# Dummy matmuls of the last phase: 20 in front of the last transposes and 16 at the end out, 10 behind the last values item in

## The chip, the cores and the metric

One Trainium2 chip, all 8 cores, one launch. The 16 images are dealt out two to a core; the cores exchange nothing. The metric is the device time of the slowest core in microseconds (us), the median of several runs.

## The reference, cut to what matters

Three layers on 16 images of 1024 tokens with 64 channels: a group-normalised attention over all tokens, a causal attention, and a mixture of 32 experts that picks tokens (each expert its 8 best of an image). What the change lies in is the end of the second and the third layer:

```python
t = t + attn(ln(t))                       # causal attention, softmax over keys
u = ln(t)
probs = softmax(u @ gate_w.T + gate_b, axis=tokens)
vals, idx = top_k(probs, 8)               # per expert and image
pooled = sum_k u[idx] * vals
out = gelu([pooled, 1] @ w1) @ w2         # per expert, with a row of ones for the bias
t = t + scatter_add(idx, out * vals)
```

## The kernel before, in words

A core holds its two images (n = 0, 1) on chip from start to end. There are six attention phases (L59): the first layer's two images, then the second layer's two images, each in two halves a = 0, 1 of the query tiles. In a phase TensorE (PE) makes scores, ScalarE (ACT) their exponentials, and PE the "values items", which sum up the values weighted by the exponentials in the PSUM bank `values_out`.

The order on each engine is written out by hand. Every engine walks through the same numbered slots (L914 for PE); tables say which slot a score, a values item (L142), a side job (`SIDES`, L99) or a block of dummies (`FILL`, L172) is in, and `LATER` (L114) moves a side job for one engine alone. Within a slot PE does scores, values items, pieces of the maxima, side jobs, and last a block of dummies. After the slots comes a tail in straight order (L931 to L989).

A **dummy** is a matmul of the zeroed bf16 tile `warm` (128x128) with itself into a bank that nobody reads then. `keep_warm` (L853) writes them into `values_out`, `fill` (L858) in these slots into the third bank of `maxima_in`. Dummies are in PE's queue like any other matmul: they delay what stands behind them, and start only when what stands ahead has been issued.

The end of PE's slots, in its order, all for image 1:

- slot 980: the last values item (L849). ACT then copies `values_out` to `out_raw` (L1097), and PE waits for that copy before it goes on, as the entry `("f2.rs1", 1)` stands in `WARM` with count 0 (L922 to L925: the wait is there for any entry, whatever its count).
- slot 983: row sums of the exponentials (L736). Slot 986: the output product (L758). VectorE (DVE) scales its result and adds it to the residual (L1342, L1348).
- slot 989: the transposes of half 0, `moe.tr0` (L766); ACT copies them to `ut` (L1057). Slot 992: the gate logits of half 0, `moe.lg0` (L774); ACT writes `logits` with the bias (L994 by L1062).
- meanwhile DVE, POOL and ACT normalise half 1 (L1354 to L1369, L1167, L589).
- slot 995: 20 dummies (`WARM["moe.tr1", 1]`, L856), then the transposes of half 1, `moe.tr1`. They wait for the normalised half 1 (L764) and, as `fin_ps` is written anew, for the logits of half 0 to be copied out (L762). Slot 998: the gate logits of half 1, `moe.lg1` (L774), then ACT's copy and DVE's maximum (L1374).
- slot 1012: 16 dummies (`FILL[1012]`, L867).
- the tail: token sums of the last four tiles (L871), 35 dummies (`WARM["turn"]`), then the transposes of the gates (L938), which wait for a chain over ACT and DVE from the last logits (L1464 to L1474); the bias product of the experts (L943), the pooled products (L949), the two expert products (L960, L977), 13 dummies, and the scatter product (L986), whose results are stored by SP and ACT.

```python
    "start": 36, "project": 23, ("f2.rs1", 1): 0, ("f2.out1", 1): 0, ("moe.tr1", 1): 20, ("moe.lg1", 1): 0,
FILL = {53: 14, 1012: 16}
```

Of the kernel before, what the change touches and what calls it, by code (L numbers as in the profile page):

```python
# [74 lines left out]
def units_of(d):  # L75
# [89 lines left out]
HIDDEN_SLOT = 1015  # L165

WARM = {
    "start": 36, "project": 23, ("f2.rs1", 1): 0, ("f2.out1", 1): 0, ("moe.tr1", 1): 20, ("moe.lg1", 1): 0,
    "turn": 35, "hidden": 0, "sums": 13,
}  # L170

FILL = {53: 14, 1012: 16}  # L172

ROWS_BY_VECTOR = [("r1b", 0), ("r2b", 0), ("r2b", 1), ("r1a", 1), ("r1b", 1)]

# [140 lines left out]
def build_layers(nc, ctx, x, x_t, out, by_channel, bo, gate_b, image_mask, b1_rows, b2_rows, w1, w2, shape_masks,  # L316
# [333 lines left out]
    def _(pe):  # L650
# [207 lines left out]
        def fill(count, slot):  # L858

            early = slot < VALUE_SLOTS[0][0]  # L860
            if early:
                pe.wait_ge(proj_low[1], 1)
            else:
                pe.wait_ge(maxima_taken, done("maxima_taken", 2, B - 1, len(PIECES_2) - 1))
            spare = values_out[:, 0:P] if early else maxima_in[:, NM - 1, 0:P]
            for _ in range(count):
                pe.matmul(spare, warm[:, :], warm[:, :], start=True, stop=True)  # L867
# [46 lines left out]
        for slot in range(SLOTS):  # L914
# [6 lines left out]
            for name, n in sides("pe", slot):  # L921
# [4 lines left out]
                side(name, n)  # L926
            if slot in FILL:
                fill(FILL[slot], slot)

# [636 lines left out]
```

## Time and profile before

| | |
|---|---|
| median of 3 runs | 158.51 us (158.25 to 159.03) |
| the profiled execution | 159.12 us |
| its slowest core, first to last instruction | 157.3 us (core 2; the eight lie between 153.1 and 157.3) |
| PE busy on that core | 138.9 us (88%) |
| DVE, ACT, POOL busy | 99.8, 68.1, 52.7 us |
| PE's share of the chain that ended last | 66% |

Times within the execution are us from the start of the core's own span. A granted clock of 1.00 is TensorE's full 2.4 GHz and 0.50 its lower level of 1.2 GHz; no other level stands in these rows, and a value between is a mean over a stretch in which it changed. "PE" rows are matmuls, "PEld" their weight loads, which run beside them. A matmul's end is modelled, so the last one of a group reads somewhat long. The idle time in brackets is that of the engine just before the group, with what ended it.

### The profile page before, as it was taken

What the parts mean: (1) busy time and instruction counts of PE and PEld (TensorE: products, weight loads), DVE (VectorE), ACT (ScalarE), POOL (GpSimd) and SP (SyncE); (2) the same over time, 40 slices, a digit from 0 to 9 for tenths busy, and PEclk for the clock granted to TensorE, in tenths of its full rate; (3) what the DMA queues carried; (4) which work ended last, traced back from release to release, by engine and by line L of the source; (5) the groups of instructions that cost most, each with busy time, mean ns of one, the idle gap of its engine ahead of it and who ended that gap; (6) DMA issues with size and microseconds to landing.
All of it is one profiled execution on the core that took longest, in us unless ns stands there. A gap on an engine that the chain in (4) does not pass through costs nothing.

```text
span 157.3 us, 2778 instructions; the slowest of 8 cores (153.1 to 157.3 us)
## 1 busy us (share of the span) xinstructions
PE 138.9 (88%) x995; PEld 83.8 (53%) x995; DVE 99.8 (63%) x286; ACT 68.1 (43%) x134; POOL 52.7 (33%) x54
## 2 busy tenths in 40 slices
PE   7579969789999999999998879999999778889891
PEld 7557537445453362344373436744664354488691
DVE  0666696999997449845689835789537563086011
ACT  2736226544444154496335593354464223244200
POOL 6052910051664702566920500823522318000000
PEclk9965556999999999999999999999999955799999
DMA  4899981000000000000000000000000000000004
GB/s 89 218 286 292 317 271 48 0 0 0 0 0 4 0 2 0 0 0 4 0 0 0 2 0 4 2 0 4 0 0 0 4 0 2 0 0 0 4 6 133
DMA packets 3344, 6.66 MB, mean 42 GB/s; under 512 B 762, under 2 KB 2554, under 8 KB 3074
## 3 DMA queue, kind: packets, MB, share of 16 engines
q1 hardware_dynamic: 2178, 5.77, 11.8%
q10 hardware_dynamic: 1152, 0.71, 2.0%
q8 instruction: 8, 0.13, 0.4%
q14 instruction: 6, 0.05, 0.1%
HBM read 5.95 MB, written 0.52 MB: 41 GB/s over the span
## 4 chain that ended last, share of the span: by engine, by line
PE 66%; DVE 15%; ACT 10%; issue 3%; DMA 3%; POOL 1%; ACTq 0%; DVEq 0%; POOLq 0%
PE values_out L849 15%; PE scores L828 8%; PE maxima_in L802 7%; DVE maxima L1406 6%; PE scores L830 6%; ACT probs L1088 4%; PE proj_ps L758 4%; PE maxima_in L774 3%; DMA xt<-in_x_t 3%; PE fin_ps L736 3%; PE values_out L856 2%; PE fin_ps L766 2%; PE fin_ps L781 2%; PE proj_ps L977 1%; PE scores L960 1%
## 5 line engine op out<-in xcount | busy, mean ns | idle before, releaser
L1088 ACT ACTIVATE probs<-scores 128x512 f32<-128x512 f32 (+3 forms) x62 | 31.1, 517 | 31.9 <-PE scores L830 29.1
L1406 DVE TENSOR_REDUCE maxima<-maxima_in 128x1 f32<-128x512 f32 (+3 forms) x62 | 34.2, 580 | 9.4 <-PE maxima_in L802 8.8
L565 POOL TENSOR_TENSOR prob_sum<-prob_sum,probs 128x1024 f32<-128x1024 f32 (+2 forms) x11 | 22.3, 2024 | 19.0 <-ACT probs L1088 9.8
L828 PE MATMUL scores<-queries_lo,keys_hi 72*128 72x512 f32 (+3 forms) x62 | 26.1, 421 | 1.9 <-ACT probs L1088 1.3
L802 PE MATMUL maxima_in<-keys,queries 128*128 128x512 f32 (+3 forms) x62 | 24.5, 437 | 1.6 <-DVE maxima L1406 1.5
L830 PE MATMUL scores<-queries,keys 128*128 128x512 f32 (+3 forms) x62 | 22.5, 364 | 0.0
L828 PEld LDWEIGHTS scores<-queries_lo,keys_hi 72*128 72x128 f32 x62 | 12.0, 193 | 14.0 <-ACT probs L1088 10.1
L849 PE MATMUL values_out<-probs,x_sb 128*64 128x512 f32 x64 | 17.0, 616 | 0.5 <-ACT probs L1088 0.3
L802 PEld LDWEIGHTS maxima_in<-keys,queries 128*128 128x128 f32 x62 | 12.4, 212 | 8.7 <-issue 6.7
L1167 POOL TENSOR_TENSOR ln_rstd<-ln_var,minus_half 128x4 f32<-128x4 f32 (+1 forms) x6 | 8.6, 1430 | 25.0 <-DVE ln_var L1361 17.9
L849 PE MATMUL values_out<-probs,normed 128*64 128x512 f32 (+3 forms) x60 | 12.0, 453 | 0.5 <-ACT probs L1088 0.3
L830 PEld LDWEIGHTS scores<-queries,keys 128*128 128x128 f32 x62 | 12.0, 193 | 0.7
L856 PE MATMUL values_out<-warm 128*128 128x128 bf16 x127 | 10.8, 261 | 1.0 <-DVE warm L1408 1.0
L856 PEld LDWEIGHTS values_out<-warm 128*128 128x128 bf16 x127 | 10.0, 121 | 2.6 <-issue 1.5
L1097 ACT COPY out_raw<-values_out 128x512 f32<-128x512 f32 x6 | 3.5, 586 | 9.4 <-PE values_out L849 9.4
L1179 POOL TENSOR_TENSOR x_bias<-x_sb,bias_full 128x512 f32<-128x512 f32 x2 | 2.6, 1279 | 13.2 <-DVE bias_full L1306 13.2
L774 PE MATMUL maxima_in<-ut,gate_rows 64*128 64x512 f32 x8 | 5.4, 758 | 1.7 <-ACT ut L1057 1.5
L1398 DVE TENSOR_TENSOR queries_lo<-fin_ps,block_rows_sb 8x512 fp32r<-8x512 f32 x6 | 4.1, 689 | 3.9 <-PE fin_ps L781 3.8
L849 PEld LDWEIGHTS values_out<-probs,x_sb 128*64 128x64 f32 x64 | 3.3, 135 | 5.8 <-issue 3.6
L1328 DVE STREAM_TRANSPOSE row_sum<-fin_ps 128x128 f32<-128x128 f32 (+1 forms) x6 | 2.2, 360 | 5.4 <-PE fin_ps L736 5.3
L565 DVE TENSOR_TENSOR prob_sum<-prob_sum,probs 128x1024 f32<-128x1024 f32 (+1 forms) x5 | 5.3, 1057 | 0.1
L849 PEld LDWEIGHTS values_out<-probs,normed 128*64 128x64 f32 x60 | 3.2, 134 | 3.9 <-issue 2.4
(202 smaller groups left out, 214.2 us busy)
## 6 DMA issues: line engine op xcount, KB each, us to landing
w_sb<-in_w SPq DMA_DIRECT2D x2, 2048.0 KB, 16.4
xt<-in_x_t SPq DMA_DIRECT2D x2, 256.0 KB, 4.8
x_sb<-in_x SPq DMA_DIRECT2D x2, 256.0 KB, 7.0
out<-t_all SPq DMA_DIRECT2D x5, 64.0 KB, 1.7
out<-t_all ACTq DMA_DIRECT2D x3, 64.0 KB, 1.8
channel_consts<-in_by_channel ACTq DMA_DIRECT2D x1, 176.5 KB, 6.9
masks_f<-in_shape_masks ACTq DMA_DIRECT2D x2, 64.0 KB, 6.5
masks_f<-in_shape_masks ACTq DMA_DIRECT2D x1, 128.0 KB, 7.9
```

Source lines behind the costliest of these rows:

```text
L565: ins = ops.tensor_tensor(view(total[:, :]), view(base[:, :]), view(new), ALU.add)
L736: mm = pe.matmul(fin_ps[r * 32:(r + 1) * 32, at:at + (hi - lo) // P * 32], ones_f[:, 0:32], source[:, lo:hi].rearrange("p (k q) -> p k q", ...
L758: mm = pe.matmul(proj_ps[:, j * width:(j + 1) * width], out_raw[:, j * P:(j + 1) * P], weights, start=True, stop=True)
L774: pe.matmul(maxima_in[:, a, :], gate_rows[part, n, :], ut[part, :], start=n == 0, stop=n == B - 1, skip_group_check=True).then_inc(fin_ste ...
L802: pe.matmul(maxima_in[:, p % NM, 0:w * P], queries[s][n][:, c * P:(c + 1) * P], keys[s][n][:, h * HALF:h * HALF + w * P], start=not diagon ...
L828: pe.matmul(bank, keys_hi[s][n][:, key_cols(t)], queries_lo[s][n][:, columns], start=not masked, stop=False, skip_group_check=masked)
L830: pe.matmul(bank, keys[s][n][:, key_cols(t)], queries[s][n][:, columns], start=False, stop=True, skip_group_check=masked).then_inc(scores_ ...
L849: mm = pe.matmul(values_out[part * C:(part + 1) * C, j0 * P:HALF], v_sb[:, t, :], probs[:, i % NP, lo:hi], start=i == 0, stop=i == last[pa ...
L856: pe.matmul(values_out[:, 0:P], warm[:, :], warm[:, :], start=True, stop=True)
L1088: nc.scalar.activation(probs[:, i % NP, lo:hi], scores[:, (PHASE_START[d] // GRAIN + u) % NST, 0:hi - lo], ACT.Exp, scale=SCALE).then_inc( ...
L1167: T.tensor_tensor(of_half(ln_rstd[:, :], a), of_half(ln_var[:, :], a), of_half(minus_half[:, :], a), ALU.pow).then_inc(norm_step, 1)
L1406: V.reduce_max(maxima[s][:, c, h:h + 1], maxima_in[:, p % NM, 0:w * P], AX.X).then_inc(maxima_taken, 1)
```

## The change

Two entries of the tables change. The 20 dummies ahead of `moe.tr1` of image 1 go (the entry stays with count 0, and with it the wait for `out_copied`, which was over long before). The 16 dummies of slot 1012 go; 10 stand in slot 981, which on PE is directly behind the last values item and ahead of the wait for ACT's copy. `fill` at this slot waits for the last maxima, which are long done, and writes to the third bank of `maxima_in`.

```diff
-    "start": 36, "project": 23, ("f2.rs1", 1): 0, ("f2.out1", 1): 0, ("moe.tr1", 1): 20, ("moe.lg1", 1): 0,
+    "start": 36, "project": 23, ("f2.rs1", 1): 0, ("f2.out1", 1): 0, ("moe.tr1", 1): 0, ("moe.lg1", 1): 0,
     "turn": 35, "hidden": 0, "sums": 13,
 }
 
-FILL = {53: 14, 1012: 16}
+FILL = {53: 14, 981: 10}
```

## Rows read from the trace of the kernel before

**Rows 1.** The page, part 2: granted TensorE clock of core 2 in 40 slices.

```profile
PEclk9965556999999999999999999999999955799999
```

**Rows 2.** All cores: span and mean granted clock.

```profile
core 2: 157.3 us, clock 0.913
...
core 4: 157.0 us, clock 0.920
...
core 6: 154.1 us, clock 0.963
```

**Rows 3.** Chain of work that ended last, core 2: start, length, piece.

```profile
132.47 2.25 PE values_out L856 x20
...
142.55 0.43 PE scores L943 x2
142.98 1.75 PE maxima_in L949 x16
```

**Rows 4.** Timeline of core 2, last values item to gate transposes: start, length, group.

```profile
124.85 0.88 PE L736 MATMUL fin_ps<-prob_sum,ones_f 128*32 128x128 f32 x16 [0.69 <-ACT out_raw L1097]
...
128.60 1.06 PE L766 MATMUL fin_ps<-masks_f,u_all 128*64 128x128 f32 x4 [0.98 <-DVE t_all L1348]
...
130.43 2.04 PE L774 MATMUL maxima_in<-ut,gate_rows 64*128 64x512 f32 x2 [0.76 <-ACT ut L1057]
...
131.30 0.65 POOL L589 TENSOR_SCALAR u_all<-t_all,ln_mv,ln_rstd 128x64 f32<-128x64 f32 x1 [0.37 <-DVE ln_shift L1366]
...
132.40 2.31 PE L856 MATMUL values_out<-warm 128*128 128x128 bf16 x20
132.51 0.69 ACT L994 ACTIVATE logits<-maxima_in,gate_b_sb 128x512 f32<-128x512 f32 x1 [2.23 <-PE maxima_in L774]
...
134.51 1.02 PE L766 MATMUL fin_ps<-masks_f,u_all 128*64 128x128 f32 x4
...
136.29 1.09 PE L774 MATMUL maxima_in<-ut,gate_rows 64*128 64x512 f32 x2 [0.76 <-ACT ut L1057]
...
137.31 1.07 PE L867 MATMUL maxima_in<-warm 128*128 128x128 bf16 x16
137.42 0.69 ACT L994 ACTIVATE logits<-maxima_in,gate_b_sb 128x512 f32<-128x512 f32 x1 [1.27 <-PE maxima_in L774]
...
138.22 0.66 PE L871 MATMUL fin_ps<-t_all,masks_f 128*128 128x128 f32 x4
...
138.72 2.12 PE L856 MATMUL values_out<-warm 128*128 128x128 bf16 x35
...
141.29 1.26 PE L938 MATMUL maxima_in<-masks_f,prob_sum 128*128 128x128 f32 x8 [0.45 <-DVE prob_sum L1473]
```

**Rows 5.** Windows of core 2: length, PE busy, clock, DMA share, GB/s.

```profile
125.00:126.00 1.00, 1.00 (x18) 0.56 0.06 16
126.00:132.00 6.00, 4.26 (x14) 0.50 0.00 0
...
135.00:136.00 1.00, 0.53 (x3) 0.82 0.00 0
```

**Rows 6.** Timeline of core 6, the same stretch.

```profile
123.95 0.64 PE L736 MATMUL fin_ps<-prob_sum,ones_f 128*32 128x128 f32 x16 [0.69 <-ACT out_raw L1097]
...
126.61 0.63 PE L766 MATMUL fin_ps<-masks_f,u_all 128*64 128x128 f32 x4 [0.98 <-DVE t_all L1348]
...
128.00 1.09 PE L774 MATMUL maxima_in<-ut,gate_rows 64*128 64x512 f32 x2 [0.76 <-ACT ut L1057]
...
129.02 2.29 PE L856 MATMUL values_out<-warm 128*128 128x128 bf16 x20
```

**Rows 7.** Windows of core 6, columns as in rows 5.

```profile
126.00:129.00 3.00, 1.63 (x6) 1.00 0.00 0
129.00:130.00 1.00, 1.00 (x11) 0.54 0.00 0
...
132.00:133.00 1.00, 0.24 (x2) 0.75 0.00 0
```

## The prediction, made blind

> **What bounds the kernel now.** I read the page first. Its row of granted clock [rows 1] shows two dips of TensorE's clock, one near the start and one some 32 us before the end; the change lies in the second. The list of cores [rows 2] says which cores matter: cores 2 and 4 are slow and have a low mean clock, core 6 is 3.2 us shorter than core 2 and has a higher one. So I follow core 2 and hold core 6 beside it.
>
> The chain of waits of core 2 [rows 3] has the 20 dummies on it: 2.25 us in which PE did nothing useful while the chain stood still. The timeline [rows 4] shows why they are on it. The logits of half 0 are out of PSUM at 132.51 + 0.69 = 133.20, and half 1 is normalised when POOL ends at 131.30 + 0.65 = 131.95. From 133.20 on the last transposes could run; they start at 134.51, behind the dummies. The 16 dummies and the 35 that follow are not on the path: PE is done with them at 140.84, the gate transposes start at 141.29, released by DVE.
>
> The windows tell the clock [rows 5]. On core 2 it was full until about 125.12 (0.56 is the mean of that microsecond) and at half up to about 135.36. Before the fall PE had idled 0.69 us for ACT's copy [rows 4]. On core 6 [rows 6, 7] the same gap didn't bring it down; it fell only at about 129.08, after two further gaps of 0.98 and 0.76 us, and was back at about 132.50. Ahead of both rises PE had worked without a gap: on core 2 for 4.9 us, from 130.43 on, on core 6 for the 3.5 us from the begin of its dummies at 129.02 [rows 4 to 7].
>
> **The change part by part, on core 2.** A rival has each choice that I make.
>
> *The 10 new dummies.* 16 of them took 1.07 us at full clock [rows 4], so 10 take about 0.67, in a gap of 0.69 that ACT's copy sets. I cost them at nothing; at half clock (20 in 2.31, so 116 ns each) they would take 1.16 and push the row sums by 0.47, which is the upper end, and none below zero. What they bring is the clock. They close the one gap that stands ahead of core 2's fall, so I take it that the fall comes later, among the two gaps that stay, as on core 6.
>
> *Row sums to the first transposes.* 3.75 us on core 2 (124.85 to 128.60), 2.66 on core 6, which was at full clock [rows 4, 6]. That is -1.09: transposes at 127.51.
>
> *First transposes to the first logits matmul.* 1.83 on core 2, 1.39 at full clock [rows 4, 6], so -0.44: the matmul starts at 128.90. With the clock down by then the 0.44 would be lost.
>
> *First logits matmul.* From its start to ACT's copy 2.08 at half clock (130.43 to 132.51); at full clock 1.13, as for the last one (136.29 to 137.42) [rows 4]. I take half, the dearer end, since the gaps of 0.98 and 0.76 are ahead of it. Copy from 130.98 to 131.67.
>
> *The 20 dummies gone.* The last transposes then wait for that copy alone. Half 1 is normalised 3.35 us after the start of the first transposes (131.95 less 128.60) [rows 4], that is at 130.86, well before. So they start at 131.72 (0.05 for the hand-over, as between DVE and PE in the chain) in place of 134.51: -2.79, of which 1.26 are the dummies and 1.53 the two earlier terms.
>
> *Last transposes and last logits matmul.* This is what the dummies gave and the change takes away: with them the clock was back for the last matmul. Now both run at half clock: 1.83 to the matmul (1.78 before), which starts at 133.55 in place of 136.29, and 2.08 to the copy in place of 1.13: +0.95 [rows 4]. The copy starts at 135.63 in place of 137.42, **-1.79**.
>
> *16 dummies gone, 35 earlier.* From the copy to the gate transposes the chain over ACT and DVE takes 3.87 (137.42 to 141.29) and holds no PE work, so they could start at 139.50. PE has to have its dummies behind it by then. It is done with the logits at 135.6; the token sums take 0.50 at full clock up to the next start [rows 4], some 1.0 at half, so the 35 start at 136.6. At 116 ns each they would last until 140.7, too late; at full clock they took 2.12, 61 ns each. PE works without a gap from 133.55 on; if the clock comes back after as long as on the two cores, 3.5 and 4.9 us, that is between 137.0 and 138.5. In the first case the 35 are done at 139.0 and cost nothing; in the last 16 are done at half and 19 follow at 61 ns, until 139.65: +0.15. I take +0.1. The 16 dummies themselves are worth nothing: they lay beside the DVE chain, which is late either way.
>
> *The rest* (from 141.29 on before) runs at full clock as it did: nothing.
>
> The sum is -1.79 + 0.1 = **-1.7 us**. The profiled execution took 159.12, of which 157.3 are the span of core 2; it lies 0.61 above the median of the runs. I take the term from the median: 158.51 - 1.7 = **156.8 us**. Core 2 stays the slowest: core 4 has the same pattern, and core 6, where the first logits matmul was at full clock already, gains little but is 3.2 shorter.
>
> **Rivals.**
>
> *The clock holds to the end of the first logits matmul.* It did on core 6 [rows 7]. Then the copy is 0.95 earlier, but the normalised half 1 (130.86) comes last, so the transposes start at about 130.9: another -0.8, 156.0 us. Against it: there the fall came right after the matmul, so it takes luck on every slow core. Chance 0.10.
>
> *The new dummies don't hold the clock.* Core 2 falls as before. The transposes then start at 133.25 in place of 134.51, -1.26; the last matmul is at half, +0.95, and 0.05 goes to its transposes: -0.26, about 158.3. For it: what lies ahead of the row sums on core 2 has more small gaps than that one. Against it: ten dummies at full rate fill nearly all of the largest, and core 6 held its clock even with it. Chance 0.16.
>
> *The clock isn't back when the 35 dummies end, and the kernel is slower.* The rises followed the 20 dummies, which are gone, and 16 more behind them. If all 35 run at half they end at 140.7 rather than 139.5: of the -1.79 some -0.6 is left. The gate transposes (1.26), the bias product (0.43) and the pooled products (1.75) [rows 3, 4] are on the path and run at half; with the 2.04 to 1.09 of the logits matmul [rows 4] that is 3.44 x 0.87 = +3.0. Together +2.4, 160.9 us, and more if the clock stays down beyond them. What decides is whether it rises before the last of the 35. Against it: last logits matmul, token sums and 35 dummies are some 7 us of PE work without a gap, more than stood ahead of either rise. Chance 0.10.
>
> A rule speaks for that rival: the Trainium skill, "TensorE: Matmul & The Clock Gate", section "Why this matters for your kernels", wants TensorE kept busy without a break to get to full clock, and the change takes 36 dummies out and puts 10 in at a place where the clock is full. By that rule the return is put off, and the time would be the 160.9 above if it is put off too far; the trace agrees in that both cores got their clock back in or right behind the dummies, but the rows also show as much work without a gap left behind.
>
> **How the numbers follow.** The forecast has the remaining chance, 0.64, with a range of its own from 156.2 (the fall after part of the first logits matmul) to 157.4 (0.44 of the first transposes lost, or 0.47 for the new dummies). The whole range, 155.8 to 158.6, takes in the holding clock and the dummies that don't help, and leaves out the slower case and little else. Half a per cent, 0.8 us, is about what a measurement of this kernel can tell from no change: 157.7 and 159.3 are the bounds. Faster: forecast and holding clock, less a bit, 0.73. Same: nearly all of the second rival, and a little of the forecast, 0.17. Slower: the third rival, 0.10.
>
> **What would show it.** Right: on the slowest cores the output product (L758) takes about 1.1 us and not 1.97, and the clock falls between the first transposes and the end of the first logits matmul; the last transposes start some 0.05 after ACT's copy and about 6.9 us after the row sums, not 9.7; the last logits matmul takes 2.04; the clock rises while the 35 dummies run, and the gate transposes still wait for DVE. Wrong: a fall right at the row sums as before (second rival), gate transposes that start behind dummies, or a half clock in L938 to L949 (third), or row sums that start more than 0.69 after the values item.

## The result, and the profile after

| | before | after |
|---|---|---|
| median of 4 runs | 158.74 us (158.25 to 159.03) | 156.86 us (155.55 to 157.46) |
| ratio after to before | | 0.9879, 95% interval 0.9835 to 0.9923 |
| profiled execution | 159.12 us | 157.26 us |
| slowest core in it | core 2, 157.3 us | core 3, 155.4 us |

The kernel is 1.2% faster, 1.9 us (0.8 to 1.7% by the interval). The forecast was 156.8 us, 1.7 below the 158.51 that it started from. The four runs after lie as far apart as the gain is large: 155.55 us in the one in which no core's mean clock was below 0.943, 156.46 to 157.46 in the three that had a core at 0.912 or 0.923. The page's row of granted clock of the slowest core after, to set beside [rows 1], and two cores of the list (span, mean clock), to set beside [rows 2]:

```profile
PEclk9965956999999999999999999999999995569999
```

```profile
core 1: 153.9 us, clock 0.955
...
core 3: 155.4 us, clock 0.923
```

The second dip is still there, and comes later. Core 3 is now the slowest, as core 2 was before, and its row sums start at 124.70 (core 2: 124.85), so the two can be laid side by side. The timeline of core 3 after, to set beside [rows 4]: start, length, group, in brackets the idle time before it and what ended that.

```profile
123.94 0.73 PE L867 MATMUL maxima_in<-warm 128*128 128x128 bf16 x10
...
124.70 0.64 PE L736 MATMUL fin_ps<-prob_sum,ones_f 128*32 128x128 f32 x16
...
125.27 1.10 PE L758 MATMUL proj_ps<-channel_consts,out_raw 128*128 128x64 f32 x8
...
127.35 0.63 PE L766 MATMUL fin_ps<-masks_f,u_all 128*64 128x128 f32 x4 [0.98 <-DVE t_all L1348]
...
128.74 2.04 PE L774 MATMUL maxima_in<-ut,gate_rows 64*128 64x512 f32 x2 [0.76 <-ACT ut L1057]
...
130.82 0.69 ACT L994 ACTIVATE logits<-maxima_in,gate_b_sb 128x512 f32<-128x512 f32 x1 [2.22 <-PE maxima_in L774]
...
131.60 1.03 PE L766 MATMUL fin_ps<-masks_f,u_all 128*64 128x128 f32 x4 [0.82 <-ACT logits L994]
...
133.40 2.04 PE L774 MATMUL maxima_in<-ut,gate_rows 64*128 64x512 f32 x2 [0.76 <-ACT ut L1057]
...
135.48 0.69 ACT L994 ACTIVATE logits<-maxima_in,gate_b_sb 128x512 f32<-128x512 f32 x1 [2.23 <-PE maxima_in L774]
...
136.38 3.20 PE L856 MATMUL values_out<-warm 128*128 128x128 bf16 x35
...
138.60 1.29 DVE L1473 SCALAR_TENSOR_TENSOR prob_sum<-prob_sum 128x512 f32<-128x512 f32 x2
...
139.42 1.19 PE L938 MATMUL maxima_in<-masks_f,prob_sum 128*128 128x128 f32 x8
```

Read it downwards. The 10 dummies lie in the gap behind the last values item, and the row sums no longer show idle time in front of them (0.69 before). The output product takes 1.10 us, its time at full clock. The first logits matmul takes 2.04, half clock. The last transposes follow ACT's copy, with no dummies between. The last logits matmul takes 2.04, where it took 1.09 before. The gate transposes have no idle time in front of them: they follow the dummies.

The windows of core 3 after (length, PE busy, granted clock, DMA share, GB/s) date the two edges of the dip (compare [rows 5]). The clock fell at 128.40 (0.70 is the mean of that microsecond), in the 0.76 us of idle time ahead of the first logits matmul, and was back at 138.64, while the 35 dummies ran:

```profile
126.00:128.00 2.00, 1.00 (x8) 1.00 0.00 0
128.00:129.00 1.00, 0.26 (x1) 0.70 0.00 0
129.00:132.00 3.00, 2.17 (x4) 0.50 0.01 3
...
138.00:139.00 1.00, 1.00 (x15) 0.68 0.00 0
139.00:142.00 3.00, 3.00 (x32) 1.00 0.00 0
```

Counted from the start of the row sums, the steps start at (us; before is core 2, after is core 3):

| step | before | forecast | after |
|---|---|---|---|
| first transposes | 3.75 | 2.66 | 2.65 |
| first logits matmul | 5.58 | 4.05 | 4.04 |
| its copy by ACT | 7.66 | 6.13 | 6.12 |
| last transposes | 9.66 | 6.87 | 6.90 |
| last logits matmul | 11.44 | 8.70 | 8.70 |
| its copy by ACT | 12.57 | 10.78 | 10.78 |
| gate transposes | 16.44 | 14.75 | 14.72 |
| end of the core | 32.5 | 30.8 | 30.7 |

### The profile page after: what moved, and what is told of

Read it like the earlier page. It is cut to its first block, busy times and chain, and to the rows that moved or that the text cites. A ratio compares the mean times of both kernels' runs of the same rounds, so it can differ in the third digit from the quotient of the medians.

```text
span 155.4 us, 2726 instructions; the slowest of 8 cores (151.5 to 155.4 us)
## 1 busy us (share of the span) xinstructions
PE 135.6 (87%) x969; PEld 81.0 (52%) x969; DVE 100.0 (64%) x286; ACT 68.1 (44%) x134; POOL 52.7 (34%) x54
## 4 chain that ended last, share of the span: by engine, by line
PE 68%; DVE 12%; ACT 9%; DMA 4%; issue 3%; POOL 1%; ACTq 0%; DVEq 0%; POOLq 0%
PE values_out L849 15%; PE scores L828 8%; PE maxima_in L802 7%; DVE maxima L1406 6%; PE scores L830 6%; ACT probs L1088 4%; PE maxima_in L774 4%; DMA masks_f<-in_shape_masks 4%; PE proj_ps L758 3%; PE values_out L856 2%; PE fin_ps L736 2%; PE fin_ps L781 2%; PE fin_ps L766 2%; PE proj_ps L977 1%; PE scores L960 1%
## 5 line engine op out<-in xcount | busy, mean ns | idle before, releaser
L802 PE MATMUL maxima_in<-keys,queries 128*128 128x512 f32 (+3 forms) x62 | 23.6, 420 | 2.0 <-DVE maxima L1406 1.9
L856 PE MATMUL values_out<-warm 128*128 128x128 bf16 x107 | 9.6, 269 | 1.0 <-DVE warm L1408 1.0
L856 PEld LDWEIGHTS values_out<-warm 128*128 128x128 bf16 x107 | 9.0, 127 | 1.1 <-DVE warm L1408 1.0
L774 PE MATMUL maxima_in<-ut,gate_rows 64*128 64x512 f32 x8 | 6.3, 882 | 1.7 <-ACT ut L1057 1.5
```

The costliest lines, as they stand in the source:

```text
L774: pe.matmul(maxima_in[:, a, :], gate_rows[part, n, :], ut[part, :], start=n == 0, stop=n == B - 1, skip_group_check=True).then_inc(fin_ste ...
L802: pe.matmul(maxima_in[:, p % NM, 0:w * P], queries[s][n][:, c * P:(c + 1) * P], keys[s][n][:, h * HALF:h * HALF + w * P], start=not diagon ...
L856: pe.matmul(values_out[:, 0:P], warm[:, :], warm[:, :], start=True, stop=True)
```

## The experiments

My theory: the 20 dummies were on the path and go; the 10 new ones put off the fall of the clock; the 35 bring it back in time. The two main rivals are that one half of the change makes all the gain. Experiments 1 to 4 ran on one chip, 5 to 8 on another. The edits of 1 and 3 are shown against the kernel before, the others against the changed kernel. Each has its ratio to the kernel before, measured on the same chip, and where I set two experiments side by side I compare these ratios (0.001 is 0.16 us). The ratio of the change itself, from four runs, is known to 0.0044 either way (0.7 us), so smaller differences from it are not resolved by the times alone.

**1. The 10 dummies alone.** Slower.

```diff
-FILL = {53: 14, 1012: 16}
+FILL = {53: 14, 981: 10, 1012: 16}
```

> The kernel before with the 10 dummies behind the last values item added; the 20 and the 16 stay. My theory: the clock on the slow cores falls some 3.7 us after the row sums in place of 0.3, so the output product takes 1.10 us in place of 1.97 and the first transposes start 2.66 after the row sums in place of 3.75; but the 20 dummies stay on the path (last transposes about 8.1 after the row sums, 9.66 before) and the clock isn't back for the last logits matmul (2.04 in place of 1.09), so about -0.5 us, 158.0. Rival, the gain is the held clock alone: -1.8, about 156.8. Rival, the gain is the 20 dummies off the path alone: no change, 158.5.

Ratio 1.0076 (1.0049 to 1.0103): +1.2 us. None of the three numbers came. The list of cores shows two kinds of core:

```profile
core 0: 152.2 us, clock 0.978
...
core 3: 158.5 us, clock 0.903
```

On core 0, and on four others, the clock did not fall at all in this stretch; the timeline of core 0 has both logits matmuls at 1.09 and the 20 dummies at full rate:

```profile
127.70 1.09 PE L774 MATMUL maxima_in<-ut,gate_rows 64*128 64x512 f32 x2 [0.76 <-ACT ut L1057]
128.72 1.29 PE L856 MATMUL values_out<-warm 128*128 128x128 bf16 x20
...
131.21 1.09 PE L774 MATMUL maxima_in<-ut,gate_rows 64*128 64x512 f32 x2 [0.76 <-ACT ut L1057]
```

On core 3, the slowest, it fell where my theory had it, and the next steps are the expected ones to the last logits matmul (row sums at 124.77, last transposes 8.12 later). What I had left out comes after that, in the timeline of core 3:

```profile
134.71 2.04 PE L774 MATMUL maxima_in<-ut,gate_rows 64*128 64x512 f32 x2 [0.76 <-ACT ut L1057]
136.69 1.89 PE L867 MATMUL maxima_in<-warm 128*128 128x128 bf16 x16
138.37 1.17 PE L871 MATMUL fin_ps<-t_all,masks_f 128*128 128x128 f32 x4
139.33 3.38 PE L856 MATMUL values_out<-warm 128*128 128x128 bf16 x35
142.54 1.04 PE L938 MATMUL maxima_in<-masks_f,prob_sum 128*128 128x128 f32 x8
```

The clock was back only at about 142 (mean of 0.52 from 141 to 142), so 16 and most of the 35 dummies ran at half. By the 2.08 and 3.87 us of the ACT and DVE chain [rows 4] the gate transposes could have started at 140.66; they started 1.9 later, behind dummies. From the row sums to the end the five cores took 28.5 to 28.8 us, where the eight cores of the kernel before took 30.2 to 32.5; core 3 took 33.7. The time is that of the slowest core, and in each of the eight runs at least one core was at 158.1 us or more with a mean clock of 0.914 or less. Against the change this kernel is 3.1 us slower; experiment 5 puts 0.9 of that down to the 16 dummies, and I ran nothing that gives the share of the 20 by itself.

**2. The 36 dummies out, nothing added.**

```diff
-FILL = {53: 14, 981: 10}
+FILL = {53: 14}
```

> The 20 and the 16 dummies out, nothing added behind the last values item. My theory: the clock falls where it fell before, the last transposes wait for the logits copy alone (8.4 us after the row sums on the slow cores), the last logits matmul takes 2.04, and the clock returns late in or only behind the 35 dummies: between -0.3 and +1.3 against the kernel before, 158.2 to 159.8. Rival, the gain is the 20 dummies off the path alone: -1.3 to -1.8, 156.7 to 157.2, and the 10 new dummies are worth nothing.

Ratio 1.0028 (1.0003 to 1.0053): +0.4 us, within the range of my theory. The rival that the 20 dummies alone make the gain is ruled out. The timeline of the slowest core, 6:

```profile
125.09 1.08 PE L736 MATMUL fin_ps<-prob_sum,ones_f 128*32 128x128 f32 x16 [0.69 <-ACT out_raw L1097]
126.10 1.97 PE L758 MATMUL proj_ps<-channel_consts,out_raw 128*128 128x64 f32 x8
...
138.51 3.89 PE L856 MATMUL values_out<-warm 128*128 128x128 bf16 x35
142.23 1.04 PE L938 MATMUL maxima_in<-masks_f,prob_sum 128*128 128x128 f32 x8
```

The clock fell at the row sums, as on core 2 before, and the 35 dummies took 3.89 in place of 2.12: the gate transposes started 17.14 after the row sums, against 16.44 in the kernel before. On five of the eight cores it fell there (output product 1.97), on cores 1, 4 and 7 later. The 10 dummies are thus worth 1.2% + 0.3%, some 2.4 us, once the 36 are out, and cost 1.2 us where the 36 stay.

**3. The 16 dummies of the end alone out.**

```diff
-FILL = {53: 14, 1012: 16}
+FILL = {53: 14}
```

> The kernel before with the 16 dummies behind the last logits matmul out, all else as before. My theory: they lie beside the chain over ACT and DVE and the clock is full there already, so no change, 158.5 within 0.3. Rival, they hold up the token sums and the tail: up to -0.9, 157.6. Rival, without them the clock falls in the tail: +1 or more.

Ratio 1.0009 (0.9988 to 1.0031): no change. In the kernel before they cost and give nothing: without them the gate transposes start 16.44 us after the row sums on core 2, as with them, and only the idle time in front of them grows, from 0.45 to 1.31 us.

**4. Dummies in the other four gaps too.**

```diff
-FILL = {53: 14, 981: 10}
+FILL = {53: 14, 981: 10, 987: 14, 990: 10, 993: 12, 996: 10}
```

> The changed kernel with dummies in the four gaps that stay as well: 14 ahead of the first transposes, 10 ahead of the first logits matmul, 12 ahead of the last transposes, 10 ahead of the last logits matmul, each about as long as the gap at full clock. My theory (what is left is the half clock between the first logits matmul and the 35 dummies): the clock doesn't fall at all; both logits matmuls take 1.09, the last transposes wait for the normalised half 1 at about 6.05 us after the row sums (6.9 in the changed kernel), and the gate transposes come some 12.5 us after the row sums in place of 14.7: -2.0 against the changed kernel, about 154.7. Rival, dummies in the path cost what they give: between -0.5 and +0.5 against the changed kernel, about 156.9.

Ratio 0.9768 (0.9742 to 0.9793), median 155.03 us: by the ratios 3.7 us better than before and 1.8 better than the change. The clock did not fall between the row sums and the gate transposes on any core. Windows and timeline of its slowest core, 3 (row sums at 124.29):

```profile
126.00:130.00 4.00, 3.60 (x42) 1.00 0.00 0
130.00:134.00 4.00, 3.57 (x36) 1.00 0.00 2
```

```profile
130.44 0.60 PE L766 MATMUL fin_ps<-masks_f,u_all 128*64 128x128 f32 x4 [0.23 <-POOL u_all L589]
...
131.80 1.09 PE L774 MATMUL maxima_in<-ut,gate_rows 64*128 64x512 f32 x2 [0.20 <-ACT ut L1057]
...
136.80 1.26 PE L938 MATMUL maxima_in<-masks_f,prob_sum 128*128 128x128 f32 x8 [1.32 <-DVE prob_sum L1473]
```

The last transposes now wait for POOL's part of the normalisation, 6.15 after the row sums, and the gate transposes come at 12.51, as expected; they did so, to 0.01, on all eight cores. The 46 further dummies cost nothing, since each block ends inside a wait (0.20 to 0.23 us of idle time are left).

**5. The change with the 16 dummies of the end kept.**

```diff
-FILL = {53: 14, 981: 10}
+FILL = {53: 14, 981: 10, 1012: 16}
```

> The changed kernel with the 16 dummies behind the last logits matmul put back. My theory, after the run with the 10 dummies alone: with the clock at half there, the 16 take some 1.8 us and push the 35 back, so the gate transposes wait for dummies and not for VectorE: +0.9 against the changed kernel, about 157.8. Rival, as the prediction had it, they are worth nothing because the chain over ACT and DVE is late either way: 156.9.

Ratio 0.9937 (0.9907 to 0.9967): 0.9 us above the change, with intervals that overlap a little, so the traces have to bear it out. Timeline of core 3, the slowest (row sums at 125.00):

```profile
135.67 1.89 PE L867 MATMUL maxima_in<-warm 128*128 128x128 bf16 x16
...
138.31 2.35 PE L856 MATMUL values_out<-warm 128*128 128x128 bf16 x35
140.50 1.04 PE L938 MATMUL maxima_in<-masks_f,prob_sum 128*128 128x128 f32 x8
```

The gate transposes start 15.50 after the row sums (14.72 in the change), 0.9 behind what the chain over ACT and DVE would allow, and the core ends 31.4 after them (30.7). Experiments 3 and 5 together: the same 16 dummies are free at full clock and cost some 0.7 to 0.9 us at half.

**6. The change with 12 dummies for the 35.** This forces the half clock of the prediction's third rival.

```diff
-    "turn": 35, "hidden": 0, "sums": 13,
+    "turn": 12, "hidden": 0, "sums": 13,
```

> The changed kernel with 12 dummies in place of 35 ahead of the gate transposes. My theory: on the slow cores the clock isn't back when they end; the gate transposes start some 14.6 us after the row sums, released by VectorE, but run at half clock (2.4 us in place of 1.2), and with them the bias product and part of the pooled products: +2 against the changed kernel, about 158.9. Rival, the return of the clock there is worth nothing: -0.1, 156.8.

Ratio 1.0153 (1.0108 to 1.0199): slower than before, and 4.3 us above the change, twice what I expected. Timeline of core 3, the slowest, and one of its windows:

```profile
137.57 1.97 PE L938 MATMUL maxima_in<-masks_f,prob_sum 128*128 128x128 f32 x8 [1.48 <-DVE prob_sum L1473]
139.33 1.06 PE L943 MATMUL scores<-b_sb,sum_diag 128*128 128x256 f32 x2
140.18 3.52 PE L949 MATMUL maxima_in<-probs,u_all 128*128 128x64 f32 x16
```

```profile
142.00:148.00 6.00, 6.00 (x48) 0.60 0.00 0
```

The transposes were in time (released by DVE after 1.48 us of idle time). Then they, the bias product (1.06) and the pooled products (3.52, where the kernel before had 1.75 on its chain [rows 3]) ran at half, and by the mean of 0.60 the clock was back only at about 146.8, behind them. I had it return earlier, and on cores 0, 4 and 5 it did: their pooled products took 1.95 to 1.98, and from the row sums to the end they took 33.0 to 33.2 us, some 2.4 more than the like cores of the change (0, 3 and 7: 30.7 to 30.8). Cores 3, 6 and 7, with 3.52 for the pooled products, took 34.8 to 35.3. The 23 dummies that are missing here are worth 4.3 us.

**7. All gaps but the first.**

```diff
-FILL = {53: 14, 981: 10}
+FILL = {53: 14, 987: 14, 990: 10, 993: 12, 996: 10}
```

> The kernel with dummies in all gaps, less the 10 behind the last values item. My theory: the clock falls near the row sums as before, the dummies of the other gaps run at half clock and outlast their gaps (0.4 to 0.6 us each), and the clock is back by the last logits matmul: gate transposes some 16.2 us after the row sums, about 158.6, so that the place behind the last values item is worth some 3.5. Rival, any four of the five gaps hold the clock: within 0.6 of the kernel with all gaps filled, 155.0 to 155.6.

Ratio 0.9922 (0.9886 to 0.9958), median 157.53 us: between the two theories. On six cores the clock never fell in this stretch, which is the rival's picture; on cores 4 and 7 it fell at the row sums, which is mine, and they set the time. Core 4, the slowest:

```profile
127.48 1.70 PE L867 MATMUL maxima_in<-warm 128*128 128x128 bf16 x14
128.97 1.06 PE L766 MATMUL fin_ps<-masks_f,u_all 128*64 128x128 f32 x4
...
131.03 1.51 PE L774 MATMUL maxima_in<-ut,gate_rows 64*128 64x512 f32 x2
...
139.72 1.26 PE L938 MATMUL maxima_in<-masks_f,prob_sum 128*128 128x128 f32 x8 [1.31 <-DVE prob_sum L1473]
```

With its row sums at 124.83 the gate transposes start 14.89 behind them, not 16.2: the clock was back sooner than I had it, in the course of the first logits matmul (1.51 in place of 2.04 or 1.09). The place behind the last values item is worth 2.4 us with the other gaps filled, by the ratios of 4 and 7; the trace has the same, 30.9 us from the row sums to the end on cores 4 and 7 against 28.5 to 28.6 on the six.

**8. 20 dummies for the 10.**

```diff
-FILL = {53: 14, 981: 10}
+FILL = {53: 14, 981: 20}
```

> The changed kernel with 20 dummies in place of 10 behind the last values item. My theory: they outlast ACT's copy by 10 dummies at some 57 ns, so the row sums start 0.55 later and all that follows too, with the same clock: +0.55 against the changed kernel, about 157.4. Rival, more dummies there carry the clock through the two next gaps too: the first logits matmul at full clock on all cores, -0.3 or better, 156.5 or less.

Ratio 0.9913 (0.9883 to 0.9943), 0.5 us above the change, with intervals that overlap: no difference is shown, and my +0.55 is neither shown nor ruled out. What the trace shows is that both effects are there. Row sums start 0.47 later behind the last values item, but on all eight cores the first logits matmul was at full clock, as the rival had it. Core 6, the slowest:

```profile
129.40 1.09 PE L774 MATMUL maxima_in<-ut,gate_rows 64*128 64x512 f32 x2 [0.76 <-ACT ut L1057]
...
135.86 3.54 PE L856 MATMUL values_out<-warm 128*128 128x128 bf16 x35
```

On cores 1, 3 and 4 the 35 dummies took 3.94, almost all at half clock, so the clock came back later there. What each of the two does to the median I can't tell apart.

## Why the prediction was right

The time and the steps up to the last logits matmul came as forecast. The steps behind it came less cleanly: the clock came back later than both bounds, the gate transposes waited for dummies, and the reason given for the 16 dummies does not hold in the changed kernel.

**The 20 dummies were on the path.** Shown: without them the last transposes start behind ACT's copy, 6.90 after the row sums. But alone this is worth nothing (experiment 2: +0.4 us with the 16 out as well). The prediction's second rival had -0.3 for that case.

**The 10 new dummies cost nothing and put off the fall.** Shown: row sums at the same distance behind the last values item (1.13), output product at 1.10, fall 3.7 us after the row sums in place of 0.3, and the reverse in experiment 2. The timelines of all cores bear it out: in the four kernels without dummies at this place (before, 2, 3, 7) the output product took 1.97 on 15 of 32 cores, in the six with them on none of 48. In the kernel before it was cores 2, 4 and 5 that fell at the row sums (32.3 to 32.5 us from there to the end); on cores 0, 1, 3 and 7, which the prediction did not look at, the clock fell only around the first transposes (31.2 to 31.5 us).

**First logits matmul at half.** Right on the two slowest cores, 3 and 7, and on core 0, where the fall came ahead of it; on core 5 it came in its course (1.54), and on cores 1, 2, 4 and 6 behind it, which is the rival of the holding clock. There the last transposes waited for POOL's part of the normalisation, as that rival said. Core 1:

```profile
127.98 1.09 PE L774 MATMUL maxima_in<-ut,gate_rows 64*128 64x512 f32 x2 [0.76 <-ACT ut L1057]
130.09 1.03 PE L766 MATMUL fin_ps<-masks_f,u_all 128*64 128x128 f32 x4 [1.01 <-POOL u_all L589]
```

Core 1 ends 30.0 us after its row sums, core 3 30.7; the four didn't set the time in this execution.

**Last logits matmul at half, +0.95.** 2.04 in place of 1.09, as forecast.

**The 35 dummies bring the clock back.** They do, and experiment 6 shows that they are needed; but this is the narrow place of the change, and the prediction had the moment wrong. Its bounds were 137.0 and 138.5; the clock was back at 138.64 on core 3, which is 138.8 on the prediction's time line (core 3 is 0.15 earlier), 5.2 us after PE began to work without a gap at 133.40. One of the two values behind the bounds was also misread. On core 6 of the kernel before, PE had worked without a gap not from the begin of its dummies at 129.02 but from the first logits matmul at 128.00 [rows 6], and it stopped at 132.17, before the clock rose:

```profile
132.00:132.50 0.50, 0.17 (x1) 0.50 0.00 0
132.50:133.00 0.50, 0.08 (x1) 1.00 0.00 0
```

By the prediction's own sum (116 and 61 ns a dummy, 35 of them from 136.6 on) a return at 138.8 would have cost 0.27 us; the measured delay is 0.07. The dummies started a little earlier than forecast (136.38, 136.5 on its time line), and the gate transposes started 0.16 ahead of the modelled end of the last dummy, which the sum counts in full. That the +0.1 of the forecast held is in part luck.

**A sign that missed.** I wrote that the gate transposes would still wait for DVE, and named transposes behind dummies as a sign against me. They did start behind dummies. DVE's pair of operations started at 138.60; with the 0.75 us that lay between it and the transposes before (140.54 to 141.29) they could have started at 139.35, and started at 139.42. That is the 0.07. On core 5 it was more: its pair started at 135.58 and its transposes at 137.04, 0.7 us late, as its 35 dummies took 3.85:

```profile
133.36 3.85 PE L856 MATMUL values_out<-warm 128*128 128x128 bf16 x35
...
135.58 1.29 DVE L1473 SCALAR_TENSOR_TENSOR prob_sum<-prob_sum 128x512 f32<-128x512 f32 x2
...
137.04 1.05 PE L938 MATMUL maxima_in<-masks_f,prob_sum 128*128 128x128 f32 x8
```

Core 5 had its row sums at 122.18, 2.5 us ahead of core 3, and ended at 153.1, so this doesn't show in the time.

**The 16 dummies.** "Worth nothing" was true of the kernel before (experiment 3) and not of the changed one, where the clock is at half when they run: there taking them out is worth some 0.7 to 0.9 (experiment 5). The sum was right since it left them out of the queue; the reason given, that the chain over ACT and DVE is late either way, was not.

**The slower rival.** I gave it 0.10 and a price of 160.9. It has two parts, and the runs show each by itself. Dummies at half clock that hold up the gate transposes are what makes experiment 1 slower; there the clock was back, at about 142, before the gate transposes ran. The half clock in the gate transposes and the products behind them is what experiment 6 shows. That its median, 160.98 us, is close to 160.9 is chance: no dummies delayed the transposes there, and on the slowest cores the clock stayed down beyond the pooled products.

The Trainium skill, "TensorE: Matmul & The Clock Gate", section "Why this matters for your kernels", wants TensorE kept busy without a break to get to full clock. Experiment 6 agrees: with 23 dummies fewer PE stood idle for 1.48 us ahead of the gate transposes, and on core 3 the clock came back at about 146.8, not at 138.64 as on core 3 of the change.

## What to carry to other kernels

Dummy matmuls that keep the clock belong into waits, behind real work and no longer than the wait: 10 in a gap of 0.69 us delayed nothing, 20 there put off the row sums by 0.47 us. In front of work that is ready they cost their full length, and nearly twice that when the clock is down (20 of them: 1.29 us at full clock, 2.31 at half). Ask of each block where it ends if it runs at half clock, since that is when it is needed. And read the slowest core: on eight cores the same program had its clock fall at different steps, and the 10 dummies that by themselves made five cores faster (experiment 1) made the kernel slower through another.

## What the runs showed of the hardware that I had not expected

Two halves of a change can each be worth nothing or less (+1.2 us and +0.4 us alone) and together 1.9 us to the good. In the change the clock of core 3 came down at 128.40, in the second of two gaps of 0.98 and 0.76 us; no longer gap lay between the row sums and there. On core 6 of the kernel before it rose at 132.50 while PE stood idle, 0.3 us after its last matmul. And matmuls of zeros in bf16, which do no useful work, put into the gaps between the real ones, were enough to hold the clock on all eight cores for the whole stretch in experiment 4 (granted 1.00 from the row sums to the gate transposes).
